# Scores in pairs, tables on 128 partitions, and every third tile of the top-k stage masked by GpSimd from a copy that ScalarE makes

## The diff under test

In L0 cross-attention and in the self-attention with 16 heads of 8, TensorE issues the scores of tiles k and k + 1 one after the other, each even k, having waited for both banks. The self-attention also gets two or three filling products before each small product of the output path. In the wide attention the fill of the ones rows comes after the signal that the constants are there, and the first tile that VectorE sums is written by scalar_tensor_tensor (0 * p + p) instead of a copy. The tables and the scan of the state-space part lay their 128 channels on two halves of 128 partitions, 64 channels each, and the scan is unrolled. In the top-k stage ScalarE copies the scores of every third tile to SBUF after their exponential, and GpSimd compares that copy with zero and multiplies the exponential by it; VectorE keeps the other two of three tiles.

```diff
@@ wide attention (L1 and L2 cross-attention, L3 attention) @@
-                eng.memset(kb_ones[64:66, :, :], 1.0).then_inc(made, 1)
+                eng.memset(ones[:, :], 1.0).then_inc(made, 1)
                 eng.wait_ge(made, 3)
-                eng.memset(ones[:, :], 1.0).then_inc(made, 1)
-                eng.wait_ge(made, 4)
                 if nk > SC:
                     eng.memset(real_row[:, :], 0.0).then_inc(made, 1)
+                    eng.wait_ge(made, 4)
+                    eng.memset(real_row[0:last_rows, :], 1.0).then_inc(made, 1)
                     eng.wait_ge(made, 5)
-                    eng.memset(real_row[0:last_rows, :], 1.0).then_inc(made, 1)
-                    eng.wait_ge(made, 6)
                 eng.sem_inc(const, 1)
+                eng.memset(kb_ones[64:66, :, :], 1.0).then_inc(ones_made, 1)
...
-                            eng.tensor_copy(to, pr).then_inc(vec_summed, 1)
+                            eng.scalar_tensor_tensor(to, pr, 0.0, pr, ALU.mult, ALU.add).then_inc(vec_summed, 1)
...
@@ L0 cross-attention @@
-                        scores(k)
+
+                        if k % 2 == 0:
+                            for j in range(k, min(k + 2, n_exp)):
+                                if j >= RB:
+                                    eng.wait_ge(e_ready, j - RB + 1)
+                            for j in range(k, min(k + 2, n_exp)):
+                                scores(j)
...
@@ small-head self-attention (L1, L2); output() and spread() each get 2 such products too @@
+                        stream_rows(slot[:, 0:BANK], 3)
...
+                            for j in (k, k + 1):
+                                if j >= RB:
+                                    eng.wait_ge(e_ready, j - RB + 1)
+                            scores(k)
+                            scores(k + 1)
...
@@ tables of the state-space part @@
-        re, ang, turns, sc = (ph.sb(x, [N, D, B]) for x in ("re", "ang", "turns", "sc"))
...
+        re, ang, turns, sc = (ph.sb(x, [P, DH, B]) for x in ("re", "ang", "turns", "sc"))
...
-                for b in range(B):
-                    mm = eng.matmul(kp[:, b:b + 1], gr[:, :, b], ones[:, :], start=True, stop=True)
+                for h in range(2):
+                    rows = slice(N * h, N * h + N)
+                    for b in range(B):
+                        mm = eng.matmul(kp[rows, b:b + 1], gr[rows, :, b], ones[rows, :], start=True, stop=True)
...
@@ its scan @@
-                with eng.Fori(0, NC - 2) as j:
-                    chain.enter(j, 5)
-                    now, new = st[:, :, bass.ds(j, 1), :], st[:, :, bass.ds(j + 1, 1), :]
-                    chain.did(eng.tensor_tensor(t1[:, :, :], now.rearrange("p c o d -> p (c o) d"),
-                                                z32r.unsqueeze(1).to_broadcast([N, 2, D]), ALU.mult))
-                    chain.did(eng.tensor_tensor(t2[:, 0, :], st[:, 1, bass.ds(j, 1), :].rearrange("p o d -> p (o d)"),
-                                                neg_zi[:, :], ALU.mult))
-                    chain.did(eng.tensor_tensor(t2[:, 1, :], st[:, 0, bass.ds(j, 1), :].rearrange("p o d -> p (o d)"),
-                                                z32i, ALU.mult))
+                for j in range(NC - 2):
+                    now, new = st[:, :, j, :], st[:, :, j + 1, :]
+                    chain.did(eng.tensor_tensor(t1[:, :, :], now, z32r.unsqueeze(1).to_broadcast([P, 2, DH]), ALU.mult))
+                    chain.did(eng.tensor_tensor(t2[:, 0, :], st[:, 1, j, :], neg_zi[:, :], ALU.mult))
+                    chain.did(eng.tensor_tensor(t2[:, 1, :], st[:, 0, j, :], z32i, ALU.mult))
                     chain.settle()
                     chain.did(eng.tensor_tensor(t1[:, :, :], t1[:, :, :], t2[:, :, :], ALU.add))
                     chain.settle()
-                    new = new.rearrange("p c o d -> p (c o) d")
                     chain.did(eng.tensor_tensor(new, new, t1[:, :, :], ALU.add))
                     chain.settle()
-                chain.leave(NC - 2)
...
@@ top-k stage @@
+    by_pool = lambda k: k % NB == NB - 1
+    n_g, n_v = n_b // NB, n_b // NB * (NB - 1)
+    V_CUT, G_CUT, S_CUT = NB - 1, 2, 1
+    nth = lambda k: k // NB if by_pool(k) else k // NB * (NB - 1) + k % NB
...
+                def second_pass(h):
+                    for k in range(NB - 1, n_b, NB):
+                        eng.wait_ge(e_ready, h * n_b + k + 1)
+                        eng.wait_ge(s_copied, h * n_g + nth(k) + 1 + S_CUT)
+                        pr = PR[:, k % NB, :]
+                        cut = copied[:, nth(k) % 2, :]
+                        eng.tensor_scalar(cut, cut, 0.0, None, ALU.is_ge).then_inc(g_mask, 1)
+                        eng.wait_ge(g_mask, h * n_g + nth(k) + 1)
+                        eng.tensor_tensor(pr, cut, pr, ALU.mult).then_inc(g_ready, 1)
...
-                        eng.wait_ge(p_ready, h * n_b + k - NB + 1 + NB)
+
+                        if by_pool(k):
+                            eng.wait_ge(s_copied, h * n_g + nth(k) + S_CUT)
+                        else:
+                            eng.wait_ge(p_ready, h * n_v + nth(k) - (NB - 1) + 1 + V_CUT)
...
-                        eng.wait_ge(p_ready, h * n_b + k + 1 + NB)
+                        if by_pool(k):
+                            eng.wait_ge(g_ready, h * n_g + nth(k) + 1 + G_CUT)
+                        else:
+                            eng.wait_ge(p_ready, h * n_v + nth(k) + 1 + V_CUT)
...
+                            if by_pool(k):
+                                eng.wait_ge(g_ready, h * n_g + nth(k) - 1 + G_CUT)
+                                eng.activation(copied[:, nth(k) % 2, :], ring_b[:, k % NB, :],
+                                               ACT.Copy).then_inc(s_copied, 1)
...
-                        if k < n_b:
+                        if k < n_b and not by_pool(k):
```

More of the change, by code:

```diff
@@ L942, in wide_attention @@
         k_here = [ph.sem(f"k_here{b}") for b in range(2)]
-        v_half = ph.sem("v_half")
+        v_half, ones_made = ph.sem("v_half"), ph.sem("ones_made")
         bias_in, const, made = ph.sem("bias_in"), ph.sem("const"), ph.sem("made")
@@ L1148, in scores @@
                         qs, ks = slice(hf * BANK, (hf + 1) * BANK), slice(i * P, (i + 1) * P)
+                        if k == 0:
+                            eng.wait_ge(ones_made, 1)
                         if i == 0:
@@ L2098, in spread @@
                     def spread(u):
+                        slot = take()
+                        stream_rows(slot[:, 0:BANK], 2)
                         eng.wait_ge(rec_ready, u + 1)
-                        slot = take()
                         for tt in range(4):
@@ L2909, in l3_state_tables @@
 def l3_state_tables(env, t, tab):
-    nc, N, B = env.nc, SSM_N, SSM_B + 1
+    nc, N, B, DH = env.nc, SSM_N, SSM_B + 1, D // 2
     zr, zi, gr, gi = tab.zr, tab.zi, tab.gr, tab.gi
@@ L2918, in l3_state_tables @@
     with Phase(env, "l3k") as ph:
-        prm = ph.sb("prm", [N, 5, D])
-        steps = ph.sb("steps", [N, B])
-        ones = ph.sb("ones", [N, 1])
-        re, ang, turns, sc = (ph.sb(x, [N, D, B]) for x in ("re", "ang", "turns", "sc"))
-        col = ph.sb("col", [N, 8, D])
+        prm = ph.sb("prm", [P, 5, DH])
+        steps = ph.sb("steps", [P, B])
+        ones = ph.sb("ones", [P, 1])
+        re, ang, turns, sc = (ph.sb(x, [P, DH, B]) for x in ("re", "ang", "turns", "sc"))
+        col = ph.sb("col", [P, 8, DH])
         kp = ph.ps("kp", [P, B])
@@ L2931, in _ @@
             def _(eng):
-                eng.dma_start(prm[:, 0, :], t["l3x_logdt"].partition_broadcast(N)).then_inc(loaded, 16)
-                eng.dma_start(prm[:, 1:5, :], t["l3x_ssm"]).then_inc(loaded, 16)
-                eng.dma_start(steps[:, :], t["l3x_steps"].partition_broadcast(N)).then_inc(loaded, 16)
+                for h in range(2):
+                    rows, ds = slice(N * h, N * h + N), slice(DH * h, DH * h + DH)
+                    eng.dma_start(prm[rows, 0, :], t["l3x_logdt"][ds].partition_broadcast(N)).then_inc(loaded, 16)
+                    eng.dma_start(prm[rows, 1:5, :], t["l3x_ssm"][:, :, ds]).then_inc(loaded, 16)
+                eng.dma_start(steps[:, :], t["l3x_steps"].partition_broadcast(P)).then_inc(loaded, 16)
             @block.gpsimd
@@ L2941, in _ @@
             def _(eng):
-                eng.wait_ge(loaded, 48)
+                eng.wait_ge(loaded, 80)
                 eng.activation(prm[:, 0, :], prm[:, 0, :], ACT.Exp).then_inc(act_done, 1)
@@ L2960, in _ @@
                 for i, dst in ((1, re), (2, ang)):
-                    chain.did(eng.tensor_tensor(dst[:, :, :], col[:, i, :].unsqueeze(2).to_broadcast([N, D, B]),
-                                                steps[:, :].unsqueeze(1).to_broadcast([N, D, B]), ALU.mult))
+                    chain.did(eng.tensor_tensor(dst[:, :, :], col[:, i, :].unsqueeze(2).to_broadcast([P, DH, B]),
```

(50 more changed lines are left out.)

## What the kernel has to compute

```python
# L0 cross-attention: 16 heads of 8, 1024 queries, 6404 keys
attn = jnp.einsum('bhqd,bhkd->bhqk', q, k) * scale
attn = jnp.clip(attn, -CLAMP, CLAMP)
attn = jax.nn.softmax(attn, axis=-1)
x = jnp.einsum('bhqk,bhkd->bqhd', attn, v).reshape(B, Nq, Cq)
...
# L3: of every row of scores only the 32 largest keep a weight
scores = jnp.einsum('bthd,bghd->bhtg', Q, K) / np.sqrt(DH).astype(np.float32)
topv, topi = jax.lax.top_k(scores, K_TOP)
probs = jax.nn.softmax(topv, axis=-1)
attn = jnp.zeros_like(scores).at[bi, hi, ti, topi].set(probs)
...
# L3: s4d
dtA = dt[:, None] * A
dC = C * (jnp.exp(dtA) - 1.0) / A
powers = jnp.exp(dtA[:, :, None] * jnp.arange(L))
K = 2.0 * jnp.einsum('dn,dnl->dl', dC, powers).real
```

## Baseline

| what | us |
|---|---|
| time, median of 3 (lowest to highest) | 8346.72 (8334.8 to 8364.96) |
| profiled execution: its time, its span | 8405.07, 8403.3 |
| TensorE busy; VectorE busy | 7204.2 (86%); 5415.9 (64%) |
| ScalarE busy; GpSimd busy | 3438.5 (41%); 3038.3 (36%) |
| L0 cross-attention, 926 to 2200: length; PE, DVE, ACT busy | 1274; 1202.47, 987.83, 893.43 |
| top-k, loop of three heads, 7133 to 7774: length; PE, DVE, ACT busy | 641; 459.12, 574.06, 181.53 |
| top-k, last second pass, 7774 to 7904: length; PE, DVE, ACT busy | 130; 117.31, 86.68, 62.84 |
| tables and the scan's inputs, 7904 to 8115: length; PE, DVE busy | 211; 86.99, 133.62 |

### One profiled run, no edit

How to read it: one execution, slowest core, us unless ns; L and a number is a source line. 1 busy time by engine, 2 the same in 40 slices (tenths; PEclk the granted TensorE clock), 3 DMA queues, 4 the chain that set the end, 5 groups by cost and what they waited for, 6 DMA issues and landing times. The chain is left out here.

```text
span 8403.3 us, 109653 instructions
## 1 busy us (share of the span) xinstructions
PE 7204.2 (86%) x38716; PEld 3164.5 (38%) x38717; DVE 5415.9 (64%) x8319; ACT 3438.5 (41%) x5970; POOL 3038.3 (36%) x2426
## 2 busy tenths in 40 slices
PE   7998899999678799999697999999999955777555
PEld 6886222222243343443322433444344321223244
DVE  4554788788534467665474666666666568888753
ACT  2332467776422244444253444444444421222311
POOL 1110000000000088888002888888888840000000
PEclk8988899999796799999887999999999976888856
DMA  1000000000000111010001111111101000000000
GB/s 33 2 1 2 17 9 6 9 8 5 32 1 10 28 29 42 15 41 1 20 7 28 29 42 30 26 42 30 42 14 41 1 13 1 1 0 0 1 3 12
DMA packets 63887, 141.08 MB, mean 17 GB/s; under 512 B 17529, under 2 KB 32386, under 8 KB 58787
## 3 DMA queue, kind: packets, MB, share of 16 engines
q1 hardware_dynamic: 62978, 133.99, 6.2%
q10 hardware_dynamic: 384, 0.39, 0.0%
HBM read 77.87 MB, written 33.95 MB: 13 GB/s over the span
## 5 line engine op out<-in xcount | busy, mean ns | idle before, releaser
L1044 POOL TENSOR_TENSOR l2x_acc<-l2x_acc,l2x_PR 128x512 f32<-128x512 f32 (+1 forms) x1430 | 1826.9, 1310 | 251.5 <-ACT l2x_PR L1281 246.7
L1281 ACT ACTIVATE l2x_PR<-l2x_ring_b 128x512 f32<-128x512 f32 x1632 | 910.6, 598 | 1030.8 <-PE l2x_ring_b L1154 1022.9
L1368 DVE TENSOR_REDUCE l2x_mx<-l2x_ring_a 128x1 f32<-128x1024 f32 x768 | 907.0, 1219 | 352.7 <-PE l2x_ring_a L1113 337.5
L1740 ACT ACTIVATE l0xs_PR<-l0xs_ring_b 128x512 f32<-128x512 f32 x1632 | 883.8, 601 | 439.4 <-PE l0xs_ring_b L1655 432.7
L1772 DVE TENSOR_REDUCE l0xs_mx<-l0xs_ring_a 128x1 f32<-128x1024 f32 x768 | 904.8, 1220 | 240.6 <-PE l0xs_ring_a L1626 234.7
L1044 POOL TENSOR_TENSOR l1x_acc<-l1x_acc,l1x_PR 128x512 f32<-128x512 f32 x710 | 907.9, 1311 | 124.1 <-ACT l1x_PR L1281 122.0
L1165 PE MATMUL l2x_oacc<-l2x_PR,l2x_V 128*64 128x512 f32 x3264 | 779.4, 603 | 0.0
L1281 ACT ACTIVATE l1x_PR<-l1x_ring_b 128x512 f32<-128x512 f32 x816 | 453.5, 598 | 540.0 <-PE l1x_ring_b L1154 535.9
L1154 PE MATMUL l2x_ring_b<-l2x_qb,l2x_kb_ones 66*128 66x512 f16 x1632 | 621.8, 381 | 0.0
L1153 PE MATMUL l2x_ring_b<-l2x_qa,l2x_ka 128*128 128x512 f16 x1632 | 620.8, 380 | 0.4 <-ACT l2x_PR L1281 0.4
L2440 POOL COPY l0f_w_s<-l0f_w_all 128x768 f32 x17 | 14.0, 822 | 1633.1 <-DMA l0f_w_all<-in_l0f_w 1390.8
(11 more groups left out here) (809 smaller groups left out, 11943.4 us busy)
## 6 DMA issues: line engine op xcount, KB each, us to landing
l2x_ka<-l2x_k_parts SPq DMA_DIRECT2D x28, 816.0 KB
l2x_k_parts<-l2x_stage SPq DMA_DIRECT2D x84, 256.0 KB
l2x_kb_ones<-l2x_k_parts SPq DMA_DIRECT2D x14, 816.0 KB
l1x_ka<-l1x_k_parts SPq DMA_DIRECT2D x12, 816.0 KB
l1x_k_parts<-l1x_stage SPq DMA_DIRECT2D x36, 256.0 KB
l0f_w_all<-in_l0f_w SPq DMA_DIRECT2D x1, 6528.0 KB, 18.2
l1x_kb_ones<-l1x_k_parts SPq DMA_DIRECT2D x6, 816.0 KB
l1x_ka<-l1x_stage SPq DMA_DIRECT2D x24, 128.0 KB
```

What stands on the lines that cost most here:

```text
L1044: eng.tensor_tensor(to, to, pr, ALU.add).then_inc(summed, 1)
L1281: eng.activation(PR[:, k % NP_, :], ring_b[:, k % RB, :], ACT.Exp, scale=scale).then_inc(e_ready, 1)
L1368: eng.tensor_reduce(m[:, tt, c:c + 1], slot[:, :], AX.X, ALU.max).then_inc(a_free, 1)
L1740: eng.activation(PR[:, k % NP_, :], ring_b[:, k % RB, :], ACT.Exp, scale=scale).then_inc(e_ready, 1)
```

## Measured

Change in run time: +0.85%.

The changed kernel took 8414.98 us (median of five, 8413.25 to 8471.58), the kernel before 8356.81 us in the same comparison: a ratio of 1.0085, 95% interval [1.0057, 1.0113], slower by 58 us where 8240 us had been forecast. The profiled execution took 8471.58 us with a span of 8469.7 us. Single executions of one kernel differ by tens of us, so what follows compares the lengths of stages and uses medians for the whole.

What follows compares the result with a forecast made beforehand. Each stage waits for the one before, so stage terms add, with TensorE bounding L0 cross-attention: -110 (L0) - 85 (state-space) + 98 (top-k) - 10 (other attentions) = -107 us, giving 8240 us, range 8140 to 8335.

Steps and rivals of the forecast that it cites:

- L0 cross-attention, forecast -110 us: L0 cross-attention: paired scores run side by side, freeing about 0.2 us a pair; a turn falls from 3.01 to 2.74 us.
- the ring of banks: L0 cross-attention: three banks take part of the gain back, because a pair waits one exponential longer; no separate size.
- Top-k, forecast +98 us: Top-k: GpSimd's tiles close a loop of 4.95 us instead of 3.24; last pass +58 us, three-head loop +40 us.
- the loop of three heads: Top-k, before the last pass: the chain asks 1.72 us against VectorE's 1.54, +40 us less hidden merges for three heads.
- State-space part, forecast -85 us: Tables and scan: tables at half the elements with ScalarE's, -55 us; scan with half the elements and no loop overhead, -30 us.
- Small-head attentions and wide ones, forecast -10 us: Two causal-size small-head attentions (pairs, filling products) and the wide ones (later ones fill): together -10 us.
- The path to a slower kernel: L0 pairs bring nothing, busy VectorE slows GpSimd, top-k +150 us, tables -85: 8410 us; chance of slower 0.08.

Runs made afterwards that it cites:

- the four altered kernels: Changed kernel with, in order: top-k stage put back (8296.75 us); six buffers, distance four (8267.56 us); GpSimd's compare left out (8274.96 us); L0 scores one by one (8416.88 us).

## Looking back

### Why the prediction was wrong

The forecast was 8240 us, faster by 1.3%; the kernel became slower by 0.85%, 8415 us against 8357 us. The cause is the top-k stage: it grew by 153 us (1048 to 1201 us), while the other stages together shrank by 87 us. In it every third tile goes through GpSimd, and the chain of value product, scores, exponential, copy, compare and multiply took 5.51 us for three tiles where TensorE alone needed 3.24. With that stage alone put back the kernel took 8297 us and was faster than before, ratio 0.9917 [0.9892, 0.9942].

The forecast summed to -107 us and the two profiled executions differ by +66 us. Of these 173 us, L0 cross-attention accounts for 123 and top-k for 55.

- **L0 cross-attention, forecast -110 us: this step failed most.** It was argued that two score products issued together run side by side and free 0.2 us a pair on the engine that bounds the stage. The stage grew by 13 us instead. In 800 us of it the score products' own busy time fell from 310.5 to 225.1 us, but TensorE's as a whole only from 758.2 to 742.0 us: before the change one of four scores already started 0.01 us after the maxima products and ran beside them, and two followed products on groups of rows at 0.2 us. Four scores held TensorE for 0.75 us before and for 0.65 us in pairs, 0.10 us saved where 0.2 us a pair had been put in, and 0.27 us a turn of four after what the ring of banks takes back. The same turn lost 0.15 us waiting for ScalarE ahead of its second pair; that the three banks are the reason was not tried alone. The pace stayed at 1021 and 1024 tiles in 800 us, and with the scores one by one again the changed kernel took 8416.9 us instead of 8415.0. The step took each score for a product that stands alone, though the trace before showed one 0.01 us behind the maxima. The Trainium skill (TensorEngine Tiling (Array Packing), "Key Properties") says that a change of tiling mode drains the engine. The trace agrees as far as it goes: a product on a group of rows starts 0.32 us after one of full height, while two of full height in the top-k stage start 0.22 us apart (7875.99 and 7876.21) and a score 0.22 to 0.23 us behind products on groups of rows. The pairs still have the filling products of full height between them.
- **Top-k, forecast +98 us, measured +153: the mechanism was right, a term was mis-sized.** The forecast closed a loop through the single buffer of GpSimd's tiles, 4.95 us for three tiles. The trace shows the same loop with 5.51 us, though the value product is tied to the next scores by TensorE's order of instructions and not by the buffer. The term is GpSimd's compare: taken at two thirds of the two-operand addition, 0.9 us, it took 1.49 us, more than the multiply of two operands at 1.27 us. In the last pass 34 turns of three tiles, each 5.51 - 3.24 us longer, make +77 us of the measured +85; where the granted clock fell the turn took 6.30 us (the compare starts at 7888.68 and 7894.98 in the changed kernel), and the clock in this pass averaged 0.88 instead of 0.97. In the loop of three heads the forecast was +40 us and the growth 66 us; how much of that difference is the compare's was not separated. Two runs show the chain to be the cause: with six buffers instead of three and the value product four tiles behind the scores instead of two, every engine doing the same work, the stage took 1024 us and the kernel 8267.6 us; with the compare left out, and three buffers, the stage took 1053 us and the kernel 8275.0 us.
- The Trainium skill (GPSIMD Engine Reference, "Engine selection") puts an operation of one input on GpSimd at roughly the rate of the line and calls two-input ones about twice as slow as VectorE's. By that the compare would have been the cheap half, at the rate of the copy named below 549 ns as an estimate (823 ns x 512 / 768). Here it took 1488 ns for 128 x 512 elements, beside 1266 ns of the two-operand multiply and VectorE's 680 ns for the whole fused mask; the measurement decides. GpSimd's copy of one input does agree: 128 x 768 elements in 823 ns, 1.07 ns for each along a partition, beside 2.9 for the compare and 1.2 for VectorE's reduction (1220 ns for 1024).
- **State-space part, forecast -85 us, measured -79:** right in size. The tables fell by 43.8 us (forecast 55), the scan by 35.4 (forecast 30).
- **Small-head attentions and wide ones, forecast -10 us, measured -19.5:** the two small-head stages fell by 18.3 and 13.9 us, the wide cross-attentions grew by 2.6 and 10.1 us, which was not forecast.
- **The path to a slower kernel:** the forecast named one, no gain in L0 as three banks starve ScalarE, and +150 us in top-k as a busy VectorE slows GpSimd down. It ended at 8410 us, and 8415 us came, but the agreement is luck in its larger half. GpSimd was not slowed down: the compare took between 1487 and 1497 ns, in the loop beside a busy VectorE as in the last pass beside one busy 58 of 209 us. In L0 the banks took 0.15 us of a turn, and the gain that they were to eat was itself only 0.10 us.

### What to carry to other kernels

Work moved to an idle engine can make a chain longer even if it makes a busy engine freer: before moving it, add up the loop through the buffer it holds (here 5.51 us for three tiles) and compare it with the pace of the bounding engine (3.24 us). More buffers together with a longer distance between the scores and the value product cured it here; where an engine's own order of instructions is a link of the loop, buffers alone leave it. An operation that no row of the profile carries can decide such a sum, as the compare did, so give it a wide range. And the gain of running products side by side is read from the engine's busy time as a whole, not from the group's: ask first beside what the product already runs.

### What the runs showed of the hardware that was not expected

- GpSimd's compare of 128 x 512 numbers with a constant took 1488 ns, its multiply of two tensors of that size 1266 ns, its copy of 128 x 768 numbers 823 ns: the number of operands does not order them.
- GpSimd's addition in the wide attentions took 1321 ns in the mean instead of 1310 over 1430 of them, in the stages that grew by 2.6 and 10.1 us (2246.4 or 2246.5 us for the longer one in all five changed kernels, 2236.3 before); what the change does there (a later fill, one fused write instead of a copy) was not tried alone, so the cause stays open.
- The first stage (L0 self-attention), which no kernel here changes, ended at 807.9, 807.3, 807.5, 784.2, 783.1 and 760.9 us in the six profiled executions (before, after, and the four altered kernels in their order above). Whole times inherit this, the lengths of the later stages do not.
- TensorE's clock was granted higher in the slower loop of top-k (0.90) than in that of the kernel before (0.83), and lower in the last pass (0.88 and 0.97). The value product of a tile took 1.91 us where the clock was at its lower level, 1.2 GHz (start 7840.56; granted 0.50 from 7838 to 7842), and 1.02 us at the upper, 2.4 GHz (start 7888.31; granted 1.00 from 7888 to 7892).
